# Ternary feed-forward weights built within the first attention of a two-layer cross-attention kernel, with rings for raw context and value stage

**Profile.** The page is one execution under the profiler, slowest core; times in us unless marked ns, Lnnn a source line. Parts: engine busy times, 40 slices in busy tenths (PEclk is TensorE's granted clock), DMA queues, the critical chain, the costliest instruction groups (busy, mean ns, idle before and its releaser), DMA issues. The chain is left out here.

```text
span 2444.8 us, 41379 instructions
## 1 busy us (share of the span) xinstructions
PE 2258.7 (92%) x15248; PEld 1462.6 (60%) x15248; DVE 1777.0 (73%) x2743; ACT 1367.7 (56%) x2091; POOL 10.5 (0%) x20
## 2 busy tenths in 40 slices
PE   6999999975859999999899999999999989999978
PEld 3444444433337676776667676676666657667655
DVE  4454545448758887888788888788878878888866
ACT  3333333314446666666566666566666666666641
POOL 0000000000000000000000000000000000000000
PEclk8999999996979999999999999999999999999999
DMA  7566666542058999999999999999999998999981
GB/s 227 184 163 220 172 226 172 175 162 106 0 152 167 182 162 174 165 190 201 176 189 150 184 166 199 201 159 189 170 161 181 193 200 166 176 179 164 161 140 37
DMA packets 1133315, 411.96 MB, mean 169 GB/s; under 512 B 1074258, under 2 KB 1076306, under 8 KB 1132626
## 3 DMA queue, kind: packets, MB, share of 16 engines
q1 hardware_dynamic: 1111554, 371.77, 76.3%
q10 hardware_dynamic: 21584, 37.76, 4.6%
HBM read 98.52 MB, written 45.63 MB: 59 GB/s over the span
## 5 line engine op out<-in xcount | busy, mean ns | idle before, releaser
L1329 ACT ACTIVATE weights<-ps,row_max 128x1024 f32<-128x1024 f32 (+1 forms) x512 | 525.0, 1030 | 425.7 <-DVE row_max L1400 425.6
L1398 DVE TENSOR_REDUCE row_max<-ps 128x1 f32<-128x1024 f32 (+1 forms) x512 | 552.2, 1119 | 220.6 <-PE ps L59 208.2
L1379 DVE SCALAR_TENSOR_TENSOR weights<-weights,row_sum 128x1857 f16<-128x1857 f32 x256 | 549.9, 2148 | 27.1 <-ACT weights L1335 27.1
L1335 ACT ACTIVATE weights<-weights,row_sum 128x1857 f16<-128x1857 f32 x256 | 472.9, 1847 | 125.9 <-DMA weightsT<-weights 79.4
L57 PE MATMUL ps<-weightsT,values 128*128 128x256 f16 (+1 forms) x1920 | 523.6, 273 | 1.5 <-issue 1.5
L58 PE MATMUL ps<-weightsT,values 128*128 128x256 f16 (+1 forms) x1920 | 523.2, 272 | 0.3 <-issue 0.3
L59 PE MATMUL ps<-weightsT,values 128*128 128x256 f16 (+1 forms) x1920 | 523.3, 273 | 0.0
L57 PE MATMUL ps<-keys,qT 128*128 128x512 f16 (+1 forms) x1024 | 373.3, 365 | 35.7 <-ACT weights L1329 27.4
L58 PE MATMUL ps<-keys,qT 128*128 128x512 f16 (+1 forms) x1024 | 372.3, 364 | 0.0
L59 PE MATMUL ps<-keys,qT 128*128 128x512 f16 (+1 forms) x1024 | 371.8, 363 | 0.0
L57 PEld LDWEIGHTS ps<-weightsT,values 128*128 128x128 f16 (+1 forms) x1920 | 187.6, 98 | 28.2 <-issue 2.8
(11 more groups left out here) (271 smaller groups left out, 3173.9 us busy)
## 6 DMA issues: line engine op xcount, KB each, us to landing
values<-v_scr SPq DMA_DIRECT2D x16, 832.0 KB, 5.9
k_scr<-k_stage SPq DMA_DIRECT2D x16, 801.0 KB, 6.2
keys<-k_scr SPq DMA_DIRECT2D x16, 801.0 KB, 6.3
ctx_raw<-in_ctx_dram SPq DMA_DIRECT2D x12, 1024.0 KB, 10.4
v_scr<-v_stage SPq DMA_DIRECT2D x48, 256.0 KB, 2.9
wp_raw<-in_L_xattn_Wq_dram ACTq DMA_DIRECT2D x32, 256.0 KB, 5.0
wq_scr<-wp_spl ACTq DMA_DIRECT2D x32, 256.0 KB, 4.2
wp_raw<-in_L_xattn_Wo_dram ACTq DMA_DIRECT2D x32, 256.0 KB, 2.8
```

Source lines behind the costliest of these rows:

```text
L1329: nc.scalar.activation(sc[:, q, o:o + w], scores_half(f), ACT.Exp, bias=mx[:, q, 2:3], scale=1.0 / (SQ * SX), accum_out=rs[:, q, f:f + 1]) ...
L1335: nc.scalar.activation(hl[:, q, 0, 0:NK], sc[:, q, :], ACT.Copy, scale=rs[:, q, 3:4]).then_inc(h_done, 1)
L1379: nc.vector.scalar_tensor_tensor(dst, src, scale, hi, ALU.mult, ALU.subtract).then_inc(done, 1)
L1398: last = nc.vector.reduce_max(mx[:, q, f:f + 1], scores_half(f), AX.X)
```

**Starting point.**

- median of 3 launches: 2447.75 us (2447.05 to 2449.46)
- profiled execution: 2446.61 us, span 2444.8 us
- granted TensorE clock, mean: 0.968 of full speed
- TensorE busy: 2258.7 us (92%)
- VectorE busy: 1777.0 us (73%)
- ScalarE busy: 1367.7 us (56%)

**Computes.**

```python
x = x + xattn0(layernorm(x), ctx, Wq, bq, Wk, bk)     # x (4,256,512), ctx (4,1601,512)
x = x + ffn0(layernorm(x), w_up, w_down)              # w_up (2048,512), w_down (512,2048)
x = x + xattn1(layernorm(x), ctx, Wq, Wk, Wv, Wo)     # 32 heads of 128, 4 key/value heads
x = x + ffn1(layernorm(x), base_W, gate_W, lora_A, lora_B)

# xattn0
Q = text @ Wq.T + bq; K = features @ Wk.T + bk
attended = softmax(Q @ K.T / sqrt(512)) @ features

# ffn0
def _weight_quant(w):                                 # ternary, forward value
    wc = clip(w, -1, 1); scale = mean(abs(wc)) + 1e-5
    return clip(round(wc / scale), -1, 1) * scale
h = act_quant(x) @ _weight_quant(w_up).T              # act_quant: per token, 8-bit levels
h = square(relu(h)); out = act_quant(h) @ _weight_quant(w_down).T
```

**Change tried.**

- The 16 small pieces per weight matrix are now 8 pieces of 128x1024 per matrix. Batches 0 and 1 sum the magnitudes of the two matrices; in batch 2 the totals and thresholds are formed; batches 2 and 3 load the pieces again, make them ternary on VectorE, and a DMA transpose writes each to its place. The separate block in the feed-forward stage is gone.
- The raw context holds 8 tiles instead of 13, refilled while the tiles are split. The value stage holds two groups of four tiles instead of 13 tiles.
- The row maximum of the scores is taken for each group of 512 as it is ready. Weight pieces, probability splits and the attended sums change places in the order of the engines.
- The value weights of the next layer are split at the start of the attention instead of in the preparation, and the context splits of the preparation are interleaved with the product tiles.
- The up-projection reads its transposed weights in a layout of 128-wide blocks.

```diff
-NFP = F // 128
+NFP = F * D // (128 * 1024)
+CTX_SLOTS = 8
...
-                "ctx": a.enter_context(nc.sbuf_tensor("ctx_raw", [128, KT0, D], fp32)),
+                "ctx": a.enter_context(nc.sbuf_tensor("ctx_raw", [128, CTX_SLOTS, D], fp32)),
+                "prob": a.enter_context(nc.sbuf_tensor("prob0", [128, NC], fp32)),
+                "upT": a.enter_context(nc.sbuf_tensor("up_T", [128, FC, DC, 128], bf16)),
+                "tot": a.enter_context(nc.sbuf_tensor("tot", [128, 2, 6], fp32)),
+                "ones": a.enter_context(nc.sbuf_tensor("ones", [128, 1], fp32)),
...
+            M["xln"] = M["prob"][:, 0:QT * D].rearrange("p (q d) -> p q d", q=QT)
+            M["dnT"] = M["ctx"][:, :, :].rearrange("p t d -> p (t d)").bitcast(bf16).rearrange("p (f n) -> p f n", f=FC)
             prepare(nc, ps, K, M, x, ctx4, Wq0, bq0, Wk0, bk0, Wk1, Wv1)
             attention0(nc, ps, K, M, ctx4, Wq1, Wo1, Wup, Wdn, k_scr, v_scr, wq_scr, wo_scr)
-        ffn0(nc, ps, K, Wup, Wdn)
+            ffn0(nc, ps, K, M)
...
+def load_context_rest(sp, M, ctx4, b):
+    for j in (2, 3):
+        sp.wait_ge(M["nat_lo"], b * KT0 + CUT_TILES[j - 2][-1] + 1)
+        load_context(sp, M, ctx4, b, j)
...
-            load_context(sp, M, ctx4, 0)
+            for j in range(2):
+                load_context(sp, M, ctx4, 0, j)
+            load_context_rest(sp, M, ctx4, 0)
+            load_context_rest(sp, M, ctx4, 0)
...
+                context_hi(4 + 2 * i, 5 + 2 * i)
+            context_hi(12)
             weight_hi(2)
-            context_hi(2)
-            context_hi(3)
-            weight_hi(3)
...
+                context_lo(4 + 2 * i, 5 + 2 * i)
+            context_lo(12)
             dve.wait_ge(s_xin, 16)
             layer_norm_stats(nc, dve, Chain(dve, s_ch), K, M["stats"], s_var, s_pow, range(NT))
             weight_lo(2)
-            context_lo(2)
-            context_lo(3)
...
-        vst = sb("v_stage", [128, KVH, KT0, 2, HD], fp16)
+        vst = sb("v_stage", [128, 2, KVH, 4, 2, HD], fp16)
...
+        fraw = sb("fp_raw", [128, 2, 1024], fp32)
+        fgt = sb("fp_less", [128, 1024], bf16)
+        tern = sb("fp_tern", [128, 2, 1024], bf16)
...
-            def ffn_pieces(n):
-
-                if n:
-                    sp.wait_ge(f_summed, 2 * n)
-                sp.dma_start(fraw[:, 0, :], Wup[n * 128:(n + 1) * 128, :]).then_inc(f_loaded, 16)
-                sp.dma_start(fraw[:, 1, :], Wdn.rearrange("h (q n) -> (h q) n", n=512)[n * 128:(n + 1) * 128, :]
-                             ).then_inc(f_loaded, 16)
+            def ffn_piece(b, n):
+
+                m = b * NFP + n
+                if m >= 2:
+                    sp.wait_ge(f_used, m - 1)
+                if b % 2 == 0:
+                    w = Wup[n * 256:(n + 1) * 256, :].rearrange("(a p) d -> p a d", p=128)
+                else:
+                    w = Wdn[n // 2 * 128:(n // 2 + 1) * 128, n % 2 * 1024:(n % 2 + 1) * 1024].rearrange(
+                        "p (a d) -> p a d", a=2)
+                sp.dma_start(fraw[:, n % 2].rearrange("p (a d) -> p a d", a=2), w).then_inc(f_loaded[n % 2], 16)
+
+            def turn_piece(b, n):
+
+                sp.wait_ge(f_used, b * NFP + n + 1)
+                if b % 2 == 0:
+                    dst = upT[:, 2 * n:2 * n + 2].rearrange("p a c n -> p (a c) n")
+                else:
+                    dst = dnT[:, n % 2 * 8:n % 2 * 8 + 8, n // 2 * 128:(n // 2 + 1) * 128]
+                sp.dma_start_transpose(dst, tern[:, n % 2]).then_inc(f_turned[n % 2], 16)
+
+            def ffn_weights(b, n):
+
+                if b >= 2:
+                    turn_piece(b, n)
+                if n + 2 < NFP:
+                    ffn_piece(b, n + 2)
+
+            def key_store(b, h):
+                sp.wait_ge(k_staged, b * KVH + h + 1)
+                sp.dma_start(k_scr[b, h], kst[:, h % 2].rearrange("p s n -> p (s n)")).then_inc(k_stored[h % 2], 16)
 
             def batch(b):
                 if b == 0:
                     for n in (2, 3):
                         turn_context(sp, M, 0, n)
+                ffn_piece(b, 0)
+                ffn_piece(b, 1)
                 if b < NB - 1:
                     sp.wait_ge(M["nat_lo"], (b + 1) * KT0)
-                    load_context(sp, M, ctx4, b + 1)
-                for h in range(KVH):
-
-                    sp.wait_ge(k_staged, b * KVH + h + 1)
-                    sp.dma_start(k_scr[b, h], kst[:, h % 2].rearrange("p s n -> p (s n)")).then_inc(k_stored[h % 2], 16)
-                    ffn_pieces(b * KVH + h)
+                    for j in range(2):
+                        load_context(sp, M, ctx4, b + 1, j)
+                ffn_weights(b, 0)
+                ffn_weights(b, 1)
+                key_store(b, 0)
+                key_store(b, 1)
+                ffn_weights(b, 2)
+                key_store(b, 2)
+                ffn_weights(b, 3)
+                ffn_weights(b, 4)
+                key_store(b, 3)
+                ffn_weights(b, 5)
+                ffn_weights(b, 6)
+                ffn_weights(b, 7)
                 for kt in range(KT0):
                     if kt in (5, 9):
                         value_stores(b, kt // 9, *VPARTS[kt // 9])
                     if b < NB - 1 and (kt % 4 == 3 or kt == KT0 - 1):
+                        if kt < KT0 - 1 and kt // 4 < 2:
+                            sp.wait_ge(M["nat_lo"], (b + 1) * KT0 + CUT_TILES[kt // 4][-1] + 1)
+                            load_context(sp, M, ctx4, b + 1, kt // 4 + 2)
...
                 for g in range(NG):
+                    probs_hi(b, 0, (g,))
                     weights_hi(b, 4 + g)
-                    probs_hi(b, 0, (g,))
                 keys_hi(b, 3, (0,))
                 exps(b, 1, (0, 1))
                 keys_hi(b, 3, (1,))
                 exps(b, 1, (2, 3))
                 keys_hi(b, 3, (2, 3))
                 for g in range(NG):
+                    probs_hi(b, 1, (g,))
                     weights_hi(b, 8 + g)
-                    probs_hi(b, 1, (g,))
...
-                act.wait_ge(v_stored, 64 * KVH * (b + 1))
                 for kt in range(KT0):
+                    if kt % 4 == 0:
+
+                        act.wait_ge(v_stored[kt // 4 % 2], 32 * KVH * (b + 1) + (kt // 8) * 16 * KVH)
...
+            act.wait_ge(M["wv_loaded"], 16)
+            nc.scalar.activation(K["wv"][:, 0], M["wv_raw"][:, :, :], ACT.Copy, scale=SW).then_inc(wv_hi, 1)
...
+            def maximum(b, q, j):
+                dve.wait_ge(s_ready, 4 * (b * QT + q) + j + 1)
+                return nc.vector.reduce_max(mx[:, q, j:j + 1], ps[:, j, 0:CUT0[j][1]], AX.X)
+
             def bias(b, q, h, chain):
 
-                dve.wait_ge(s_ready, b * QT + q + 1)
-                for j, (o, w) in enumerate(CUT0):
-                    last = nc.vector.reduce_max(mx[:, q, j:j + 1], ps[:, j, 0:w], AX.X)
-                chain(last)
+                chain(maximum(b, q, 3))
...
-            def magnitudes(b, h):
-
-                n = b * KVH + h
-                dve.wait_ge(f_loaded, 32 * n + 32)
+            def magnitudes(b, n):
+
+                dve.wait_ge(f_loaded[n % 2], b * (NFP // 2 * 16) + n // 2 * 16 + 16)
+                nc.vector.tensor_scalar(fraw[:, n % 2, :], fraw[:, n % 2, :], 1.0, -1.0, ALU.min, ALU.max).then_inc(f_half, 1)
+                dve.wait_ge(f_half, b * NFP + n + 1)
+                nc.vector.tensor_reduce(K["part"][:, bass.ds(b, 1), n:n + 1].rearrange("p a n -> p (a n)"), fraw[:, n % 2, :],
+                                        AX.X, ALU.add, apply_absolute_value=True).then_inc(f_used, 1)
+
+            def totals():
+
+                dve.wait_ge(f_used, 2 * NFP)
                 for i in range(2):
-                    nc.vector.tensor_scalar(fraw[:, i, :], fraw[:, i, :], 1.0, -1.0, ALU.min, ALU.max).then_inc(f_clamped, 1)
+                    last = nc.vector.reduce_sum(tot[:, i, 0:1], K["part"][:, i, :], AX.X)
+                last.then_inc(f_total, 1)
+
+            def thresholds(bank):
+
                 for i in range(2):
-                    dve.wait_ge(f_clamped, 2 * n + i + 1)
-                    nc.vector.tensor_reduce(K["part"][:, i, bass.ds(n, 1)], fraw[:, i, :], AX.X, ALU.add,
-                                            apply_absolute_value=True).then_inc(f_summed, 1)
+                    last = nc.vector.tensor_scalar(tot[:, i, 1:2], bank[:, 4 + i:5 + i], 1.0 / (F * D), EPS, ALU.mult, ALU.add)
+                last.then_inc(f_totalled, 1)
+                dve.wait_ge(f_totalled, 1)
+                for i in range(2):
+                    nc.vector.tensor_scalar(tot[:, i, 2:3], tot[:, i, 1:2], 0.5, None, ALU.mult)
+                    last = nc.vector.tensor_scalar(tot[:, i, 3:4], tot[:, i, 1:2], -0.5, None, ALU.mult)
+                last.then_inc(f_totalled, 1)
+                dve.wait_ge(f_totalled, 2)
+
+            def ternary(b, n):
+
+                i = b % 2
```

(158 more changed lines are left out.)

105 lines of the change are left out of this document (25 added, 80 removed).

**Outcome.** Slower: a run takes 0.97% more time than it did.

The changed kernel is slower: 2470.89 us median of 4 launches (2468.85 to 2473.46), against 2447.4 us for the kernel before, a ratio of 1.0097 with a 95% interval of 1.0081 to 1.0113. The forecast was 2411 us.

A forecast was written before the change was run, and what follows sets the result against it. The prediction took the exposed ternary work before the feed-forward stage and TensorE's waits in the attention as the time to win: 34 + 9 + 4 - 2 - 8 = 37 us, so 2448 - 37 = 2411 us, range 2399 to 2423 us.

The forecast's parts named there:

- The bridge: Between first attention and feed-forward stage: ternary work there lies wholly on the path; removing it saves 34 us.
- VectorE's extra work: Inside the attention: the moved work adds about 8 us per batch on a half-idle VectorE, costing 2 us in all.
- The preparation: Before the attention: value-weight split moved out of its tail, context splits filling gaps between product tiles; 4 us saved together.
- The new orders: Inside the attention: early bank maxima and probabilities ahead of weight pieces save 9 of 27 us of TensorE's waits.
- The rings for context and value stage: Sync queue: refills, context transposes and value stores queue up, ScalarE waits, first feed-forward pieces arrive late; 2 us per batch, 8 us.
- the strongest way to a loss: Sync queue: ring waits over 12 us in every batch eat the gain, ending near 2455 us; slower given 0.02.

**Why the prediction was wrong.**

The main cause: the change takes 34.2 us out of the bridge (the time between the last value product of the first attention and the first token transpose of the feed-forward stage) and lengthens that attention by 66.7 us, from 486.4 to 553.1 us. So the kernel takes 2470.89 instead of 2447.4 us, where 2411 us had been forecast. The ternary work did not vanish into idle time. It came back as larger pieces on VectorE and as loads of twice the bytes, both within fixed orders of engines that TensorE already waited for. TensorE's idle time grew from 37.5 to 77.0 us, and 16 of its 18 waits of 2 us or more within the changed attention were followed within 5 us by a fall of the granted clock (in the kernel before, 2 of 5). Where the idle time went, TensorE's waits in the attention in us:

| TensorE waits for | before | changed | VectorE's work cut | loads cut |
|---|---|---|---|---|
| key split | 18.9 | 28.8 | 24.4 | 17.2 |
| probabilities | 7.8 | 19.9 | 12.5 | 11.4 |
| attended sum | 7.9 | 9.7 | 5.8 | 9.8 |
| bias column | 1.7 | 8.2 | 3.6 | 8.2 |
| value stage | 0 | 9.4 | 7.4 | 9.6 |
| all idle time | 37.5 | 77.0 | 54.7 | 57.3 |
| busy | 448.9 | 476.1 | 463.5 | 455.8 |

"VectorE's work cut" is the changed kernel with each piece treated over 8 of its 1024 columns, "loads cut" with its piece loads cut to an eighth.

- **The bridge, forecast at 34 us saved: right.** It fell from 47.9 to 13.7 us. The preparation gave 4.7 us, where 4 had been booked for it and the orders of its context splits.
- **VectorE's extra work, booked at 2 us because the engine is half idle: the step that failed first.** With each piece treated over 8 of its 1024 columns, and all else as in the changed kernel, the attention took 518.2 instead of 553.1 us. The size of the work had been forecast rightly: about 8 us per batch, and VectorE's busy time in the attention rose by 34.2 us (232.7 to 266.9 us). Its price was not. The cut takes away 48.4 us of work, more than was added, so its 34.9 us are not exactly the price of the added part, but they are far from 2 us. A busy share of 48% says that VectorE has time, not that it has it where a piece is put. In batches 0, 1 and 3 a piece stands directly ahead of the bias column, for which TensorE waits. Timeline of VectorE in batch 1, changed kernel:

```profile
205.12 0.43 DVE L767 TENSOR_TENSOR qT<-prob,qT 128x256 f16<-128x256 f32 x1 [0.89 <-ACT qT L603]
205.46 0.69 DVE L712 TENSOR_SCALAR fp_raw<-fp_raw 128x1024 f32<-128x1024 f32 x1
206.28 1.22 DVE L714 TENSOR_REDUCE ffn_part<-fp_raw 128x1024 f32 x1
207.41 0.21 DVE L798 TENSOR_SCALAR cc<-ps,c 128x2 f32<-128x2 f32 x1
```

  TensorE waits 2.38 us there, where the longest of these waits was 0.4 us before. The four waits for the column stay at 8.2 us in all when only the loads are cut. Further on in the same batch a piece sits between the split of a weight piece and a probability split:

```profile
238.70 0.69 DVE L671 SCALAR_TENSOR_TENSOR wp_spl<-wp_raw,wp_spl 128x512 f16<-128x512 f32 x1 [3.88 <-ACT wp_spl L565]
239.31 0.69 DVE L712 TENSOR_SCALAR fp_raw<-fp_raw 128x1024 f32<-128x1024 f32 x1
240.13 1.22 DVE L714 TENSOR_REDUCE ffn_part<-fp_raw 128x1024 f32 x1
241.27 0.68 DVE L675 TENSOR_REDUCE mx<-ps 128x1 f32<-128x512 f32 x1
241.87 0.68 DVE L671 SCALAR_TENSOR_TENSOR probT<-ps,probT 128x512 f16<-128x512 f32 x1
242.46 0.68 DVE L671 SCALAR_TENSOR_TENSOR wp_spl<-wp_raw,wp_spl 128x512 f16<-128x512 f32 x1
...
244.93 0.69 DVE L671 SCALAR_TENSOR_TENSOR wp_spl<-wp_raw,wp_spl 128x512 f16<-128x512 f32 x1 [1.59 <-ACT wp_spl L565]
...
246.46 0.69 DVE L671 SCALAR_TENSOR_TENSOR k_stage<-ps,k_stage 128x512 f16<-128x512 f32 x1
```

  The piece takes 2 us and the maximum 0.6 us. ScalarE had written the high part of the weight piece at 241.2 us; VectorE makes its low part only from 242.46 us on, 1.3 us late; ScalarE stores and converts the next piece after that, and the key split, for which TensorE sits idle 5.0 us, starts at 246.5 us. But VectorE's work is the smaller part of this wait: it was 4.5 us with that work cut, 1.7 us with only the loads cut, and 3.2 us in the kernel before. The 3.88 us of idle time in the first line are spent on a weight piece for whose load ScalarE itself waited 3.94 us.
- **The loads, not in the sum at all: as large.** The attention reads both weight matrices twice instead of once, in transfers of 512 KB instead of 256 KB. With only these loads cut to an eighth and VectorE's work kept, the attention took 513.1 us, 40.0 us less (by the medians of all runs, 35 us, against 33 us for the cut work). VectorE stood 4.1 and 3.4 us for two pieces that had not landed; with the loads cut it was 1.3 and 1.4 us. ScalarE's waits for the weight pieces of the third step fell from 96.3 to 75.6 us, though those pieces are loaded from ScalarE's own queue. The Trainium skill says in "DMA: Bandwidth & Descriptors", section "Issuing engines are not separate DMA queues", that transfers started by different engines run on the same 16 DMA engines and interleave; this pair of runs agrees, with 20.7 us less waiting in one engine's transfers when another's were cut. The cut is to an eighth of the loads and so takes away more than the change added; what the added half alone costs was not run.
- **The new orders, booked as 9 us saved: the sign was wrong.** The kernel before with the new orders alone took 2466.65 us against 2446.59 us. The early maxima did what was expected (the key products behind the scores went from 9.5 to 8.1 us in batch 1 of the changed kernel), but the weight pieces moved back, and the second attended sum, which frees the bank for the second value tile, stands behind the last of them (in batch 1 it starts at 268.8 instead of 264.6 us): with the new orders alone, TensorE's waits on the attended sums rose from 7.9 to 21.3 us. In the changed kernel, the orders of before put back made the attention 19.5 us shorter; with VectorE's work cut and the value stage of 13 tiles they brought almost nothing (2429.52 to 2426.68 us), so their price depends on the rest. Only the waits on TensorE's list were read for the forecast, not what stands behind the pieces that made way.
- **The rings for context and value stage, booked at 8 us: about right in size.** With a value stage of 13 tiles the attention took 11.8 us less; no run took the ring of raw context back. The wait is the one foreseen: the stores of the first group go out behind two transposes that hold the sync queue for 8.5 us, while ScalarE needs the group back. Sync queue of the changed kernel, batch 1:

```profile
293.37 0.38 SPq L166 DMA_DIRECT2D ctx_raw<-in_ctx_dram  x1
293.85 8.48 SPq L186 DMA_TRANSPOSE ctx_T<-ctx_nat  x2
302.39 2.04 SPq L520 DMA_DIRECT2D v_scr<-v_stage  x4
```

  ScalarE stood until 307.7 us. As the strongest way to a loss, ring waits of over 12 us in every batch had been named; there were three waits, 15.6 us in all. That a loss, near 2455 us, had been thought of is no merit of the forecast, since this mechanism made only a small part of it.
- **The clock, not in the sum: 27.2 us.** TensorE's busy time for the same matmuls rose from 448.9 to 476.1 us, at a mean granted clock of 0.92 instead of 0.99. Where VectorE's work and the loads were both cut, with a value stage of 13 tiles and the orders of before, it was 447.3 us at 0.99 again. The forecast had counted a wait once. Here 39.5 us of added idle time came with 66.7 us of added time.

The parts do not simply add: 34.9, 40.0, 19.5 and 11.8 us make 106 us, more than the 66.7 us lost. The first two of them take away more than the change put in (the work and loads of the kernel before go as well), and a shorter wait in one place can move to the next. With the value stage of 13 tiles and the orders of before in place, cutting VectorE's work was worth about 25 us (2446.95 to 2426.68 us, by the ratios to the kernel before 1.0018 and 0.9917), and cutting the loads on top 31 us (2393.65 us, ratio 0.9792). How the 66.7 us divide exactly stays open. Open too is the part of the 16 DMA transposes in the last two batches, which are on the sync queue only in the changed kernel: they were never taken out alone. From TensorE's longest key wait of one batch to that of the next the kernel lost 12.9 us between batches 0 and 1, where there are none, and 20.7 us between batches 2 and 3.

**What to carry to other kernels.**

Before work is moved from an exposed stretch into a stage with idle engines, look for the slot: what stands behind it in that engine's fixed order, who waits for that, and what its transfers share the DMA engines with. A busy share can't tell. When an engine's order is changed, read also the waits of what is moved back, and for a stage at full TensorE clock count that a new wait costs more than its length: here 39.5 us of added idle time came with a loss of 66.7 us, and with the new orders alone 12.5 us with 17.7 us. With 34 us to win, the bridge could carry its pieces only where they cost less than that; here they did not cost less, even with the old orders and the full value stage (2446.95 us against 2442.71 us).

**What the runs showed of the hardware.**

- The granted clock fell after waits as short as 2.0 us, but not after every longer one. TensorE waited 2.38 us for the bias column at 205.3 us in batch 1 of the changed kernel, and the following scores ran at a clock of 0.50 between 208 and 212 us. In the kernel before, a wait of 1.99 us ended at 128.0 us, and the next 5 us ran at 0.66; two waits of the same 1.99 us in batches 1 and 2 and one of 3.23 us at 355.9 us were followed by 5 us at 1.00. So the length of a single wait does not tell what it will cost. The Trainium skill describes in "TensorE: Matmul & The Clock Gate", section "What's actually happening", a gate that passes either half or all of the clock pulses, by how busy TensorE has been; its two levels, 1.2 and 2.4 GHz, fit the rows (0.50 and 1.00), and a value between them, as 0.66, is the mean of a stretch that holds both.
- The sync queue was held for 7.3 to 8.5 us by the first pair of context transposes of a batch's values in the changed kernel, where a load of 1 MB had gone out just before, and for 4.8 to 6.0 us by the second pair. In the kernel before, without that load, the first pairs held it for 5.1 to 6.6 us and the second for 5.3 to 5.6 us. That the load is the reason was not tested. The plain load itself held the queue for 0.4 us; the value stores behind the transposes waited for all of it.
